# Layer 1 attention: softmax weights turned in 32x32 blocks by VectorE and exchanged through DRAM, one step later, in place of TensorE's turns

**Profiler page.** One profiled execution on the slowest core, in us unless ns is written; L12 is line 12 of the kernel. 1 busy time (PEld: TensorE's weight loads), 2 busy tenths in 40 slices (PEclk: granted clock), 3 DMA queues, 4 the chain that ended last, 5 costly groups with the idle time before them and its releaser, 6 DMA issues. The chain is left out here.

```text
span 2186.0 us, 45039 instructions
## 1 busy us (share of the span) xinstructions
PE 2129.5 (97%) x14656; PEld 1868.8 (85%) x14656; DVE 1502.5 (69%) x4832; ACT 1067.4 (49%) x2791; POOL 739.6 (34%) x656
## 2 busy tenths in 40 slices
PE   7899999998999999999999999999999999999998
PEld 5677777766899999999999999999999997888886
DVE  5466666665777778777777777778787895333336
ACT  6888887883444434444445345444444443222222
POOL 5454454422323333324324324234233235110011
PEclk9999999999999999999999999999999999999999
DMA  2121101123500000000000001001000000100002
GB/s 92 40 69 49 48 10 38 39 78 114 229 0 20 30 0 19 29 0 19 29 0 19 29 0 47 1 0 48 0 0 19 0 0 30 30 22 26 19 19 77
DMA packets 19833, 73.06 MB, mean 33 GB/s; under 512 B 2624, under 2 KB 3136, under 8 KB 17600
## 3 DMA queue, kind: packets, MB, share of 16 engines
q1 hardware_dynamic: 19776, 72.36, 9.3%
HBM read 55.57 MB, written 16.78 MB: 33 GB/s over the span
## 5 line engine op out<-in xcount | busy, mean ns | idle before, releaser
L1640 ACT ACTIVATE kept_rows<-kept_rows,a_nmax 128x128 f32<-128x128 f32 (+1 forms) x512 | 227.4, 446 | 63.1 <-DVE a_nmax L1734 61.9
L986 DVE CUSTOM_DVE_ANT_0 kept_weights<-bank,kept_mask 128x256 f32<-128x256 f32 (+1 forms) x512 | 152.1, 353 | 126.7 <-issue 79.5
L1654 ACT ACTIVATE kept_turned_q<-kept_rows 128x256 fp32r<-128x256 f32 x126 | 52.8, 419 | 362.7 <-POOL kept_rows L1453 362.7
L1453 POOL TENSOR_TENSOR kept_rows<-kept_rows,kept_weights 128x512 f32<-128x512 f32 x126 | 163.6, 1298 | 190.4 <-DVE kept_weights L49 190.4
L1848 POOL TENSOR_TENSOR kept_weights<-kept_weights 128x256 f32<-128x256 f32 x63 | 46.6, 740 | 511.3 <-DVE kept_weights L49 511.3
L26 PE MATMUL bank<-a_XT_hi,kept_Wq_lo 128*128 (+1 forms) x768 | 214.4, 279 | 0.0
L25 PE MATMUL bank<-a_XT_lo,kept_Wq_hi 128*128 (+1 forms) x768 | 214.4, 279 | 0.0
L24 PE MATMUL bank<-a_XT_hi,kept_Wq_hi 128*128 (+1 forms) x768 | 214.4, 279 | 0.0
L24 PE MATMUL bank<-a_Wo_hi,kept_turned_q 128*128 128x512 f32 x512 | 206.8, 404 | 0.0
L25 PE MATMUL bank<-a_Wo_lo,kept_turned_q 128*128 128x512 f32 x512 | 201.2, 393 | 0.0
L26 PE MATMUL bank<-a_Wo_hi,a_o_lo 128*128 128x512 f32 x512 | 200.5, 392 | 0.0
(11 more groups left out here) (352 smaller groups left out, 6612.9 us busy)
## 6 DMA issues: line engine op xcount, KB each, us to landing
kept_stage<-w_attn SPq DMA_DIRECT2D x7, 1536.0 KB, 6.1
kept_stage<-w_attn SPq DMA_DIRECT2D x8, 1024.0 KB, 4.8
kept_raw<-w_ffn SPq DMA_DIRECT2D x8, 513.0 KB, 3.5
kept_rows<-xT SPq DMA_DIRECT2D x8, 512.0 KB, 5.7
l_X<-x SPq DMA_DIRECT2D x8, 512.0 KB, 3.9
x<-l_X SPq DMA_DIRECT2D x16, 256.0 KB, 2.0
x2T_hi<-kept_stage SPq DMA_DIRECT2D x8, 512.0 KB, 4.3
x2T_lo<-kept_stage SPq DMA_DIRECT2D x8, 512.0 KB, 5.2
```

The lines of the kernel that those rows point to most:

```text
L986: dve.tensor_tensor_reduce(t, src, msk, -SCALE, BIG, ALU.add, ALU.min, nmax[:, st, j:j + 1]).then_inc(masked, 1)
L1453: eng.tensor_tensor(q32[:, hs, :], q32[:, hs, :], tmp[:, hs, :], ALU.add).then_inc(q_rot, 1)
L1640: act.activation(t, t, ACT.Exp, bias=nmax[:, j:j + 1], scale=-1.0, accum_out=rsum[:, j:j + 1]).then_inc(exp_done, 1)
```

**Old kernel.**

| what | value |
|---|---|
| median of 3 executions | 2187.76 us (2186.99 to 2188.23) |
| the profiled execution | 2187.78 us, span 2186.0 us |
| TensorE busy | 2129.5 us, 97% of the span |
| VectorE busy | 1502.5 us, 69% |
| ScalarE busy | 1067.4 us, 49% |
| GpSimd busy | 739.6 us, 34% |
| 1200 to 1400 us (ten steps of layer 1's attention): TensorE, VectorE, ScalarE, GpSimd busy | 200.00, 156.80, 86.48, 67.42 us; granted TensorE clock 1.00 |
| 540 to 550 us (the first steps, loads): DMA share, rate | 1.06, 412 GB/s |

**Task.**

```python
q = (x @ wq).reshape(B, T, H, HD).transpose(0, 2, 1, 3)    # B 8, T 256, H 32, HD 128
k = (x @ wk).reshape(B, T, KV, HD).transpose(0, 2, 1, 3)   # KV 8
v = (x @ wv).reshape(B, T, KV, HD).transpose(0, 2, 1, 3)
q = q * cos + _rotate_half(q) * sin
k = k * cos + _rotate_half(k) * sin
k, v = jnp.repeat(k, rep, axis=1), jnp.repeat(v, rep, axis=1)
scores = jnp.einsum('bhtd,bhsd->bhts', q, k) * (1.0 / np.sqrt(HD))
att = jax.nn.softmax(jnp.where(mask, scores, -jnp.inf), axis=-1)
out = jnp.einsum('bhts,bhsd->bhtd', att, v)
return out.transpose(0, 2, 1, 3).reshape(B, T, H * HD) @ wo
```

**Modification.** TensorE's `turn` is left for the last step only. Instead VectorE turns each 32x32 block of the normalised weights in place (`blocks_turned`), three instructions of 128x512 for each step. A DMA writes the blocks to DRAM (768 KB), and four DMAs read them back so that each block row lands on the partitions where it belongs (`blocks_out`, `blocks_in`). ScalarE takes the high half of what came back, and VectorE the low half, from SBUF and not from PSUM (`blocks_high`, `blocks_low`). The turned weights lie in blocks of 32 columns, which `values` reads through a strided view. This takes a step more, so `values` runs on n-2 and `rows` on n-3, and V has two slots. In VectorE's step, the first half of the normalisation stands ahead of the keys, and the low halves and block turns ahead of the queries. The diagonal scores, in plain float32, wait for the rotated queries only, and for the masking of the step before in place of the turned weights. The loads of sequences 3 to 7 and of Y are issued behind the first exchange.

```diff
         @block.sync
+            def blocks_out(m):
+                sp.wait_ge(p_turned, 3 * m + 3)
+                if m > 0:
+                    sp.wait_ge(pT_in, 64 * m)
+                sp.dma_start(p_blocks, blocks).then_inc(p_out, 16)
+
+            def blocks_in(m):
+                sp.wait_ge(p_out, 16 * m + 16)
+                if m > 0:
+                    sp.wait_ge(o_done, 2 * m)
+                for i in range(P // BL):
+                    dst = pT[1][i * BL:(i + 1) * BL, :].bitcast(F32).rearrange("p (a r) -> p a r", a=P // BL)
+                    sp.dma_start(dst, p_lines[i]).then_inc(pT_in, 16)
...
+            load_xT(2)
+            sp.dma_start(raw[:, 0:QO], wa[:, 0, KV + QO:]).then_inc(raw_in, 16)
+            blocks_out(0)
+            blocks_in(0)
+            for b in range(3, B):
+                load_xT(b)
+            sp.dma_start(Y[:], x2).then_inc(xt_in[3], 16)
+            for m in range(1, STEPS - 1):
+                blocks_out(m)
+                blocks_in(m)
+                if m % B == 2 and m // B + 1 < G:
+                    load_qkv(m // B + 1)
+                if m % B == B - 1:
+                    load_wo(m // B + 1)
...
         @block.tensor
             def scores(m):
...
-                pe.wait_ge(k_lo, m + 1)
-                pe.wait_ge(q_lo, 2 * m + 2)
-                pe.wait_ge(pT_lo, 3 * m)
+                pe.wait_ge(k_rot, m + 1)
+                pe.wait_ge(q_rot, 2 * m + 2)
+                pe.wait_ge(masked, 8 * m)
                 for h in range(HG):
                     mm = pe.matmul(bank[:, SQ0, h * P:(h + 1) * P], q32[:, h, 0:P], k32[:, 0:P], start=True, stop=True)
                 mm.then_inc(s_done, 1)
+                pe.wait_ge(k_lo, m + 1)
+                pe.wait_ge(q_lo, 2 * m + 2)
...
-            def step(n, b, g, g_rows):
+            def step(n, b, g, g_rows, odd):
                 if not isinstance(n, int) or n >= 2:
                     scores(n - 1)
                 project(n, b, g)
-                turn(n - 1)
+                if not isinstance(n, int) or n >= 3:
+                    rows(n - 3, g_rows)
                 if not isinstance(n, int) or n >= 2:
-                    rows(n - 2, g_rows)
-                values(n - 1)
+                    values(n - 2, odd)
...
         @block.scalar
+            def blocks_high(m):
+                act.wait_ge(pT_in, 64 * m + 64)
+                if not (isinstance(m, int) and m == 0):
+                    act.wait_ge(o_done, 2 * m)
                 for i in range(3):
-                    act.wait_ge(p_turned, 3 * m + 1 + i)
-                    if i == 0 and not (isinstance(m, int) and m == 0):
-                        act.wait_ge(o_done, 2 * m)
+                    c = slice(4 * i, 4 * i + 4)
+                    act.activation(pT_by_block[0][:, c], pT_by_block[1][:, c].bitcast(F32), ACT.Copy).then_inc(pT_hi, 1)
...
         @block.vector
+            def blocks_turned(m):
+                dve.wait_ge(p_ready, 8 * m + 8)
+                if not (isinstance(m, int) and m == 0):
+                    dve.wait_ge(p_out, 16 * m)
+                for c, keys_of in ((slice(0, 8, 2), slice(2 * P, 3 * P)), (slice(1, 8, 2), slice(0, P)), (slice(8, 12), slice(P, 2 * P))):
+                    dve.transpose(p_sent[:, c], p[:, :, keys_of].rearrange("p h (s q) -> p h s q", q=BL)).then_inc(p_turned, 1)
+
+            def blocks_low(m):
                 for i in range(3):
                     dve.wait_ge(pT_hi, 3 * m + 1 + i)
+                    c = slice(4 * i, 4 * i + 4)
+                    t = pT_by_block[1][:, c]
+                    dve.tensor_tensor(t, t.bitcast(F32), pT_by_block[0][:, c].bitcast(F32), ALU.subtract).then_inc(pT_lo, 1)
...
-            def step(n, b_rows, split=None, complete=None):
-                scored(n - 1, None if isinstance(n, int) and n < 2 else n - 2)
+            def step(n, odd, b_rows, split=None, complete=None):
+                scored(n - 1, 1 - odd, None if isinstance(n, int) and n < 3 else n - 3)
+                normalised(n - 1, 0)
                 keys(n)
-                normalised(n - 1)
+                normalised(n - 1, 1)
+                if not isinstance(n, int) or n >= 2:
+                    blocks_low(n - 2)
+                blocks_turned(n - 1)
                 queries(n, 0)
                 queries(n, 1)
                 if complete is not None:
                     statistics(complete)
-                turned(n - 1)
-                if not isinstance(n, int) or n >= 2:
-                    accumulate(n - 2, b_rows)
+                if not isinstance(n, int) or n >= 3:
+                    accumulate(n - 3, b_rows)
                 if split is not None:
                     split_wq(split)
```

More of the change, by code:

```diff
@@ L1377, in _, with attention1 @@
             epilogue(B - 1)
-def attention1(nc, x2, x2T_hi, x2T_lo, w_attn, w_ffn, b2_row, cos, sin, mask, ident, stage, early, rows_t, raw1, b2, Y, x2T_stored, Wk, Wv, Wq, bank, turned_q, turned_k, vT, weights, handed, mhalf, begun):
+def attention1(nc, x2, x2T_hi, x2T_lo, w_attn, w_ffn, b2_row, cos, sin, mask, ident, stage, early, rows_t, raw1, b2, Y, x2T_stored, Wk, Wv, Wq, bank, turned_q, turned_k, vT, weights, handed, mhalf, begun, blocks, p_blocks):
     G, HG, HD = 8, 4, 128
@@ L1401, in attention1 @@
         q32, q, tmp, k32, k = rotated_views(turned_q, rows_t, weights)
-        V = tuple(turned_q[:, i * S:(i + 1) * S].rearrange("p (t d) -> p t d", t=TT) for i in range(2))
+        V = (tuple(turned_q[:, i * S:(i + 1) * S].rearrange("p (t d) -> p t d", t=TT) for i in range(2)),
+             tuple(q[0][:, 2 * i:2 * i + 2, 0:P] for i in range(2)))
         p = rows_t[:, HG * S:HG * S + 3 * HG * P].rearrange("p (h t) -> p h t", h=HG)
         pT = pair("pT", [P, 3 * HG * P])
+        BL, NB = 32, 3 * HG
+        p_sent = blocks.rearrange("p (s c q) -> p c s q", s=P // BL, c=NB)
+        p_lines = p_blocks.rearrange("(a s) (b r) -> b s a r", s=BL, b=P // BL)
+        pT_by_block = tuple(t[:].rearrange("p (a c q) -> p c a q", a=P // BL, c=NB) for t in pT)
         o = turned_q[:, 2 * S:6 * S].rearrange("p (h t) -> p h t", h=HG), sb("o_lo", [P, HG, S], F32R)
@@ L1409, in attention1 @@
         Q0, KVB, S0, SQ0, Y0 = 0, 2, 3, 5, 6
-        ffn_in, xt_in = sem("ffn_in"), {b: sem(f"xt_in{b}") for b in (2, 3)}
-        y_in, raw_in = sem("y_in"), sem("raw_in")
+        xt_in = {b: sem(f"xt_in{b}") for b in (2, 3)}
+        raw_in, p_out, pT_in = sem("raw_in"), sem("p_out"), sem("pT_in")
+        XT_LOADS = 32 * (B - 3) + 16
         w_hi, wkv_lo, wq0_lo, wq1_lo, wo_lo = sem("w_hi"), sem("wkv_lo"), sem("wq0_lo"), sem("wq1_lo"), sem("wo_lo")
@@ L1458, in _, with load_qkv, load_wo @@
         def _(sp):
[L1459 to L1469, removed]
+            def blocks_out(m):
[10 more added lines that the diff above has]
+                    sp.dma_start(dst, p_lines[i]).then_inc(pT_in, 16)
+            def load_qkv(g):
                 sp.wait_ge(wo_lo, g)
                 sp.dma_start(raw, wa[:, g, 0:KV + QO]).then_inc(raw_in, 16)
+            def load_wo(g):
                 sp.wait_ge(wkv_lo, g)
@@ L1475, in _, with load_xT @@
                 sp.dma_start(raw[:, 0:QO], wa[:, g, KV + QO:]).then_inc(raw_in, 16)
-            sp.wait_ge(ffn_in, 32)
+            def load_xT(b):
+                sp.wait_ge(x2T_stored, 32 * (b + 1))
+                for half, src in zip(XT, (x2T_hi, x2T_lo)):
+                    sp.dma_start(half[:, b - 2].bitcast(F32), src[:, b]).then_inc(xt_in[min(b, 3)], 16)
+            load_xT(2)
[12 more added lines that the diff above has]
+                    load_wo(m // B + 1)
+            sp.dma_start(raw1[:], w_ffn[:, 0, 0:raw1.shape[1]]).then_inc(xt_in[3], 16)
+            sp.dma_start(b2[:], b2_row.partition_broadcast(P)).then_inc(xt_in[3], 16)
+            sp.wait_ge(xt_in[3], XT_LOADS + 32)
         @block.tensor
@@ L1501, in project @@
                 for h in range(HG):
-                    if h % 2 == 0 and (not isinstance(n, int) or n >= 2):
-                        pe.wait_ge(o_lo, 2 * n - 3 + h // 2)
+                    if h % 2 == 0 and (not isinstance(n, int) or n >= 3):
+                        pe.wait_ge(o_lo, 2 * n - 5 + h // 2)
                     for kt in range(KT):
@@ L1552, in rows, with values @@
                     mm.then_inc(y_done, 1)
-            def values(m, last=False):
+            def values(m, slot, by_block=True):
+                v = V[slot]
                 pe.wait_ge(v_lo, m + 1)
@@ L1557, in values @@
                     pe.wait_ge(pT_lo, 3 * m + 1 + i)
[L1558 to L1561, removed]
+                    if not isinstance(m, int) or m < STEPS - 2:
+                        pe.wait_ge(q_parts, 2 * m + 5 + i)
+                    if by_block:
+                        x = tuple(t[:, 4 * i:4 * i + 4] for t in pT_by_block)
+                        out = bank[:, Q0 + i, :].rearrange("p (c a q) -> p c a q", c=4, q=BL)
+                    else:
```

(177 more changed lines are left out.)

8 lines of the change are left out of this document (3 added, 5 removed).

**Predicted.** The prediction took a loop of 19.3 us a step, not TensorE, as the bound: 2187.8 less 45 saved plus 20 given back gives about 2162 us; likeliest 2160, range 2112 to 2212.

**Effect.** Slower: a run takes 3.1% more time than it did.

The changed kernel takes 2255.19 us (median of 4, 2253.1 to 2255.9) against 2187.38 us (median of 4): 1.0308 times the time before, 95% interval 1.029 to 1.0326. It is slower by 68 us.

A forecast was written before the change was run, and what follows sets the result against it.

The forecast's parts named there:

- TensorE would no longer set the step: Layer 1: the loop, not TensorE, sets the step, so TensorE's 77 us of turns would not all come back.
- the price of a block turn: VectorE's three block turns of 128x512 a step: 1.89 us for three, taken from an equally large low half.
- 17.6 us of work for VectorE per step: VectorE's step with the three block turns added: about 17.6 of 18.8 us needed.
- a slower end: Block turns at twice 0.63 us: loop 21.2 us, time near 2280; chance of slower 0.19.
- step 1: Loop from score products over keys, queries and GpSimd's low half: 19.3 us a step, 45 us saved over 62 steps.
- from keys to queries: VectorE, keys' to queries' rotation: 4.25 before, less 1.4 for the first normalisation, plus 1.9 and 1.9, makes 6.6 us.
- step 2: At seven group changes GpSimd's weight split starts behind the later queries: about 2 us each, 14 in all given back.
- The loads that wait behind the first exchange: At the start, the other sequences' loads wait behind the first exchange: about 6 us given back.
- step 3: End of the stage: the forecast sum had no term for it.

**Why the prediction was wrong.**

**Main cause, as shown.** The change put VectorE's low halves and block turns, 3.6 us a step, between its rotation of the keys and its rotation of the queries. What needs the rotated queries starts that much later: GpSimd's low half of them with the score products behind it, and TensorE's products with the turned weights, which write the banks that the rotation reads, with ScalarE's high half and VectorE's low half of their output behind them. Closed by VectorE's own work, each of these two paths fills 19.7 us in an ordinary step, one without new weights; they end within 0.05 us of each other, and no run separates them. That uses up the 1.23 us a step that TensorE saved, and leaves no slack where new weights are split. With the rotation moved ahead of the low halves and block turns, and nothing else altered, the time fell from 2255 to 2177.7 us, 0.9964 of the time before (0.995 to 0.9978): ordinary steps from 19.76 to 18.86 us, group changes from 25.7 to 21.2, steps in which Wo is split from 21.4 to 18.8.

**Where the time lies.** The span grew by 66.8 us, and the forecast was 25 us less. Of the 92 us between, some 40 lie in the ordinary steps, 36 at the group changes and the splits of Wo, and 15 at the end of the stage.

**Right: TensorE would no longer set the step.** The prediction doubted that the 77 us of TensorE's turns would come back as time. With twelve unused transposes a step put back on TensorE, 76 us of work, the changed kernel rose by only 10 us, to 2264.8. With each block turn cut from 128x512 to one block column of 128x32 it fell to 2179.7 us and the ordinary step to 18.63 us.

**Right: the price of a block turn.** No row showed one, and it was taken as 0.63 us, that of a low half of its size. Three took 1.88 to 1.89 us. The forecast of 17.6 us of work for VectorE per step held too: 19.70 us less 2.1 of waits. The way in which the prediction saw a slower end, a block turn of twice that price, was not what happened.

**Wrong step 1: the size of the loop.** The prediction followed the queries from the rotation over GpSimd's low half into the score products, and from there over keys and values back to the rotation. It got 19.3 us, 0.7 us less than before, and 45 us in all (0.7 us in 62 steps are 43). This path is in the trace and has no slack, so its mechanism was right, but it takes 19.7 us. From the score products to the keys it measured 5.3 us (5.4 forecast), from the queries' rotation to the next score products 7.3 (7.3 forecast), and from keys to queries 7.1 where 6.6 were forecast. There the forecast took 1.4 us off for the first weights' normalisation, which did move ahead; but the second weights' normalisation, which stayed, grew from 1.5 to 2.1 us. The slow ones of its scalings run at the same time as GpSimd's two instructions on the keys; that these are the reason was not tried. The ordinary step before was also 19.89 us and not 20.0, so that only 0.13 us a step and 5 us in all came back. Besides, the forecast left out the second path of the same length, the products with the turned weights that wait for the same rotation.

**Wrong step 2: the group change.** The prediction priced a group change, where the next weights are split, at 2 us, 14 us in all, for GpSimd's later split. Measured were 25.7 us against 20.0, 40 us in all, and 10.5 us more where Wo is split. With the new weights, their splits and the waits for them left out the same intervals were 19.84 and 19.70 us and the time 2202.9. So the splits, which before had cost 0.1 us at a group change, now lie in the loop. Part of it is a cost that the prediction didn't have at all: VectorE stood 2.5 us on the mean (12.7 us in five jumps) at the jump back of its group loop, which now holds eight copies of the step. With the loop written out the standstill was gone, the group changes fell to 22.9 us, and the time to 2225.8 us. The Trainium skill, page "Runtime: NRT & Kernel Launch", section "Instruction fetch mechanics", says that an engine's instructions are fetched in sequence and that a taken branch out of the present window must first load its target; the trace agrees, with 2.64 us in the row of VectorE. A loop of six copies still stood 2.56 us. In the kernel before, with four copies and a wait of 0.80 us at the same place, VectorE went on without a standstill; whether the length of the loop or that of the wait makes the difference was not tried alone. Where nothing was waited for ahead of the jump it cost less: 0.64 to 0.80 us with the rotation moved ahead, and with the splits left out the group change took 19.84 us. After the wait of 5.00 us at a group change TensorE also ran 4.3 us at a granted clock of 0.50, which is 1.2 GHz.

**Right at the start, wrong step 3 at the end of the stage.** The loads that wait behind the first exchange were forecast to cost 6 us at the start; the first steps took 6.2 us more, and VectorE waits 5.95 us there for the load of Y. The end was not in the sum: from the last score products to the end of the kernel it took 403.9 us against 392.1, and the last three intervals 3.6 us more. One more step of the pipeline now drains there; that this is the cause is read from the order of the work and was not tried alone.

**What stays open.** Which of the two paths behind the queries' rotation limits the ordinary step is not shown. With VectorE's group loop written out the ordinary steps fell by 0.2 us too; in the changed kernel the steps outside that loop were already as short, but what in the loop costs this was not traced. Nor were the rotation moved ahead and the loop written out tried together.

**What to carry to other kernels.**

When work moves from a saturated engine to one with slack, draw the second engine's whole step as a loop, with everything that waits for its work, results and freed buffers alike: where in its order the moved work stands can be worth more than the work itself (77 us here, for an exchange of two groups of lines). Work that others wait for goes first, work that only a later step needs goes into the time in which the engine would wait for them. And a loop body that is unrolled to carry the change can put a reload of instructions right behind a wait; try it written out in full, or move the wait away from the jump.

**What the runs showed of the hardware.**

- A block turn of 128x512 float32 by VectorE took 0.677 us on the mean, three in a row 1.88 us; a low half of the same size 0.679 us from SBUF, and 0.685 us from PSUM before.
- Beside GpSimd's additions in SBUF the low half from SBUF, with two inputs there, took 1.15 us on the mean in the kernel with the rotation moved ahead, and a GpSimd addition 1.74 us where the one beside the rotation took 1.30. The Trainium skill, page "SBUF — State Buffer", section "Who interferes with whom", says that a VectorE instruction with two SBUF inputs contends with a GpSimd instruction that reads SBUF; the trace agrees with these numbers.
- After a jump back in VectorE's program, with six and with eight copies of the step in the loop, VectorE stood 2.4 to 2.7 us where a wait of 3.2 us had ended just ahead of it (3.0 to 3.5 with small block turns or with transposes put back on TensorE), and 0.64 to 0.80 us where there was no wait ahead. With four copies and a wait of 0.80 us, in the kernel before, it did not stand.
